# Masks written expert by expert, ScalarE copies for the shared expert, and shorter rounds of first choices

**Trace summary.** The page is one execution under the profiler, slowest core; times in us unless marked ns, Lnnn a source line. Parts: engine busy times, 40 slices in busy tenths (PEclk is TensorE's granted clock), DMA queues, the critical chain, the costliest instruction groups (busy, mean ns, idle before and its releaser), DMA issues.

```text
span 496.9 us, 10143 instructions
## 1 busy us (share of the span) xinstructions
PE 444.0 (89%) x3132; PEld 384.1 (77%) x3133; DVE 260.9 (53%) x827; ACT 258.4 (52%) x604; POOL 233.3 (47%) x253
## 2 busy tenths in 40 slices
PE   6999979989999999999987599959999999999930
PEld 3888845667888865787866589959999999999930
DVE  2156668746666664265688967322333333324396
ACT  2456652136666654456455084414555556555694
POOL 3015666015566564200637777731555565565540
PEclk8999989999999999999999699989999999999985
DMA  9999992112222205700101111132244325413479
GB/s 231 361 367 338 377 322 67 33 26 76 81 76 76 56 17 177 257 1 1 40 25 51 55 45 53 50 93 56 66 118 126 102 79 144 113 48 88 134 278 312
DMA packets 58643, 62.33 MB, mean 125 GB/s; under 512 B 9676, under 2 KB 41055, under 8 KB 58610
## 3 DMA queue, kind: packets, MB, share of 16 engines
q1 hardware_dynamic: 50914, 48.32, 31.7%
q0 software_dynamic: 7168, 12.56, 7.6%
q10 hardware_dynamic: 528, 1.05, 0.7%
HBM read 32.44 MB, written 31.69 MB: 129 GB/s over the span
## 4 chain that ended last, share of the span: by engine, by line
PE 71%; DVE 13%; issue 5%; POOL 5%; DMA 3%; ACT 1%; SPq 0%; POOLq 0%; DVEq 0%; ACTq 0%
PE PS L1679 14%; PE PS L1325 8%; PE PS L1387 5%; POOL rows L611 5%; PE PS L1469 4%; PE PS L1421 4%; PE PS L1595 4%; PE PS L1669 4%; PE PS L1667 4%; PE PS L1668 4%; PE PS L1454 3%; PE PS L1430 2%; PE PS L1456 2%; PE PS L1455 2%; PE PS L1580 2%
## 5 line engine op out<-in xcount | busy, mean ns | idle before, releaser
L622 POOL DMA_INDIRECT back<-grp_y,grp_i x70 | 69.3, 990 | 66.7 <-DVE grp_y L1253 53.0
L611 POOL DMA_INDIRECT rows<-disp,slot x64 | 63.5, 993 | 63.1 <-DVE slot L1081 43.9
L1679 PE MATMUL PS<-w2r,act 128*128 128x128 f32 x640 | 77.7, 275 | 0.0
L1679 PEld LDWEIGHTS PS<-w2r,act 128*128 128x128 f32 x640 | 74.7, 192 | 0.0
L586 POOL DMA_INDIRECT back<-act,blk_i x48 | 46.9, 976 | 51.8 <-DVE act L1024 30.8
L790 ACT ACTIVATE act<-PS,b1r 128x256 f32<-128x256 f32 x160 | 62.6, 473 | 13.5 <-PE PS L1669 13.5
L1253 DVE TENSOR_TENSOR grp_y<-PS,b2r 128x256 f32<-128x256 f32 x40 | 17.0, 424 | 84.8 <-PE PS L1679 84.8
L575 POOL DMA_INDIRECT rows<-disp,slot x32 | 32.1, 1002 | 50.7 <-issue 42.9
L644 ACT ACTIVATE xh<-PS 128x256 fp32r<-128x256 f32 (+1 forms) x48 | 20.1, 418 | 61.7 <-PE PS L1325 61.7
L1667 PE MATMUL PS<-xh,w1h 128*128 128x256 f32 x160 | 48.3, 302 | 0.0
L1669 PE MATMUL PS<-xh,w1l 128*128 128x256 f32 x160 | 45.2, 283 | 0.0
(11 more groups left out here) (258 smaller groups left out, 965.4 us busy)
## 6 DMA issues: line engine op xcount, KB each, us to landing
rows<-zrow SPq DMA_DIRECT2D x32, 260.0 KB, 5.5
grp_x<-rows SPq DMA_DIRECT2D x40, 130.0 KB, 2.9
w_raw<-in_f_gate_up SPq DMA_DIRECT2D x8, 512.0 KB, 7.7
back<-zrow SPq DMA_DIRECT2D x8, 512.0 KB, 8.0
back<-back SPq DMA_DIRECT2D x16, 256.0 KB, 6.2
blk_x<-rows SPq DMA_DIRECT2D x48, 65.0 KB, 1.9
acc<-in_x SPq DMA_DIRECT2D x8, 256.0 KB, 5.6
y0g<-back SPq DMA_DIRECT2D x8, 256.0 KB, 2.8
```

The lines of the kernel that those rows point to most:

```text
L611: gp.indirect_dma_start(rows1, bass.IndirectOffsetOnAxis(ap=slot[:, k, t:t + 1], axis=0), disp[:, t, :], None, bounds_check=E1 * CAP - 1, ...
L622: gp.indirect_dma_start(back, bass.IndirectOffsetOnAxis(ap=grp_i[v % (2 * NX)][:, u:u + 1], axis=0), grp_y[k][:, u, :], None, bounds_check ...
L1679: last = mm(PS[5 + k][:, u * P:(u + 1) * P], act[k][:, c, u * P:(u + 1) * P], w2r[e][:, c, :], start=c == 0, stop=c == C1 - 1)
```

**Old kernel.**

| what | before |
|---|---|
| median of 3 runs | 499.78 us (499.76 to 500.82) |
| the profiled execution | 498.6 us, span 496.9 us |
| TensorE busy | 444.0 us (89%) |
| VectorE busy | 260.9 us (53%) |
| ScalarE busy | 258.4 us (52%) |
| GpSimd busy | 233.3 us (47%) |
| chain that ended last | PE 71%, DVE 13%, issue 5%, POOL 5%, DMA 3% |
| GpSimd's layer 1 scatters (L611) | 64, 63.5 us busy, 993 ns each |
| longest wait of TensorE after 255 us | 5.3 us, for grp_x<-rows |

**Task.**

```python
# layer 0: per-sequence matrix, then top-1 of 16 experts (F = 256) + shared expert
out = jnp.einsum('bnc,bcd->bnd', x, weights[subjects]) + b[subjects][:, None, :]
logits = x @ w_router.T
_, top_idx = jax.lax.top_k(logits, 1)
scores = jax.nn.sigmoid(logits) * mask
...
# layer 1: adapter and layer norm per language, then top-2 of 8 experts (F = 512)
gates = jax.nn.softmax(logits, axis=-1)
mask1 = jax.nn.one_hot(jnp.argmax(gates, axis=-1), nE)
mask2 = jax.nn.one_hot(jnp.argmax(gates * (1.0 - mask1), axis=-1), nE)
pos1 = jnp.cumsum(mask1, axis=0) - mask1
mask1 = mask1 * (pos1 < capacity)
pos2 = jnp.cumsum(mask2, axis=0) - mask2 + jnp.sum(mask1, axis=0, keepdims=True)
mask2 = mask2 * (pos2 < capacity)
...
hmid = jax.nn.silu(jnp.einsum('ech,ehf->ecf', expert_in, w1) + b1[:, None, :])
expert_out = jnp.einsum('ecf,efh->ech', hmid, w2) + b2[:, None, :]
y = jnp.einsum('nec,ech->nh', combine, expert_out)
shared = jax.nn.silu(x @ sw1 + sb1) @ sw2 + sb2
out = y + 0.1 * shared
```

**Patch.** It has three parts. The mask's compare (in `first_max`) runs over the same elements in another order, expert outside and tile inside, so that it writes the mask in its own order and reads the keys in strides. The rounded copy `xh` of the shared expert's features moves from VectorE to ScalarE: a new function `split_high` there waits, copies and signals `s_hi`, on which VectorE waits before it writes `xl`. ScalarE makes the copy for n = 0 at the start of the loop's step 8, those for 1 and 2 after the loop, and the copy for n + 2 after the SiLUs of n. The rounds of layer 1's first choices become 8, 4, 4, 4, 4, 4 and 4 tiles.

```diff
+        s_hi = sem("s_hi")
...
-        round_tiles = [RT] * (NT // RT - 2) + [G] * (2 * RT // G)
+        round_tiles = [RT] * (NT // RT - 3) + [G] * (3 * RT // G)
...
+            def split_high(n):
+                eng.wait_ge(b_xn, n + 1)
+                eng.wait_ge(b_w1, NCH * min(NG - 1 + n, NG))
+                if n >= 2:
+                    eng.wait_ge(s_gu, C1 * (n - 1))
+                cp(xh[n % 2][:, :], featT[:, n * GP:(n + 1) * GP]).then_inc(s_hi, 1)
+
             copy_x1(0)
             for n in range(NG + 2):
+                if n == NG:
+                    split_high(0)
                 if n + 1 < NG:
                     copy_x1(n + 1)
...
             copy_rows(NG - 1)
+            split_high(1)
+            split_high(2)
             for n in range(1, NG):
                 shared1_silu(n)
+                if n + 2 < NG:
+                    split_high(n + 2)
...
                 link(v.tensor_reduce(best, w3(keys), AX.X, ALU.max))
-                link(v.tensor_tensor(out, w3(keys), bc(best.unsqueeze(2), shape), ALU.is_equal))
+                link(v.tensor_tensor(out.rearrange("p i e -> p e i"), w3(keys).rearrange("p i e -> p e i"),
+                                     bc(best.unsqueeze(1), [P, ne, n]), ALU.is_equal))
...
                 f = featT[:, n * GP:(n + 1) * GP]
-                link(v.tensor_copy(xh[n % 2][:, :], f))
+                dve.wait_ge(s_hi, n + 1)
                 v.tensor_tensor(xl[n % 2][:, :], f, xh[n % 2][:, :].bitcast(fp32), ALU.subtract).then_inc(s_sp, 1)
```

**Outcome.** The edit hardly moved the run time (-0.47%).

The changed kernel took 497.29 us (median of 18 runs, 494.22 to 499.14) against 499.66 us for the kernel before on the same chips (median of 18, 496.85 to 501.35). The ratio is 0.9953 with a 95% interval of 0.9935 to 0.9971: 2.35 us faster (1.4 to 3.2 us).

A forecast was written before the change was run, and what follows sets the result against it. The prediction took VectorE's chain to the second choices' slots as the bound, with GpSimd's scatters behind it. Masks 0.77 + 0.4, copies 0.45 + 0.2 (sum 1.8) and layer 0's 0.5 made 2.3 us: 497.5 us, range 496.0 to 499.4.

The forecast's parts named there:

- VectorE's chain to the second choices' slots sets the start of the routed experts: About 254 to 287 us: VectorE runs almost without idle; savings before the second slots reach the end if GpSimd is free.
- The sizes of the mask writes: Layer 1's chain: second choices' mask falls from 1.27 to 0.50 us, 0.77 saved; four small masks save 0.4 in all.
- Layer 0 was sized at 0.5 us: Layer 0's chain has masks of 0.74 us; some are hidden, so their saving was counted as 0.5 us.
- The earlier copy: VectorE's earlier copy of the shared expert's features, replaced by a wait on ScalarE's last normalisation: counted as 0.2 us saved.
- The later copy: VectorE's 0.42 us copy between second choices' mask and ranks, moved to an idle ScalarE: 0.45 us saved with its gap.
- The shorter rounds would free GpSimd 1.6 us earlier, ahead of the second slots: Layer 1's first choices: GpSimd's 6.66 us idle before tile 8 shrinks, so it finishes about 1.6 us earlier, lifting a 1.17 us cut-off.
- No gain or a loss, as the loop's extra ranks and waits on ScalarE push the normalisations later: Layer 1's loop: delay exceeds the masks' saving, time ends at 500.4 us; chances 0.16 within 0.2%, 0.06 slower.
- 1.8 + 0.5 = 2.3 us: Predicted total gain: 1.8 us from masks and copies ahead of the second slots, plus 0.5 us from layer 0's masks.

**Why the prediction was right in size, and where its steps missed.**

The main cause of the measured gain is the order in which the mask is written. With that one instruction changed alone the kernel took 496.12 us against 499.45 (ratio 0.9939, 0.9914 to 0.9964), as much as the whole change gave (0.9953, 0.9935 to 0.9971) within the intervals. The shorter rounds alone gave 1.0013 (0.9984 to 1.0042), and masks and rounds without ScalarE's copies gave 0.9953 (0.9925 to 0.9981), the same as the whole.

**VectorE's chain to the second choices' slots sets the start of the routed experts: right, and shown for added time.** The prediction said that what VectorE saves ahead of those slots reaches the end, if GpSimd is free by then. With the second choices' mask written five times, 5.2 us more on VectorE, the kernel took 6.5 us longer (3.8 to 9.2). For saved time it is shown in the profiles only by its parts, below.

**The sizes of the mask writes: near.** The prediction gave 0.77 us for the second choices' mask and about 0.1 us for each of the four small ones. Measured were 1.27 to 0.61 us, so 0.66 us, and 0.30 to 0.21 us, so 0.36 us for the four.

The Trainium skill, "Vector Engine (DVE) Microarchitecture Reference", section 5.2, lists 1.05 ns per column for three contiguous streams and 1.73 ns where one source hops 4 KiB at every element, so 0.68 ns more. The trace is near that: the new mask reads in strides of 32 bytes and takes 0.61 us where a contiguous operation of 256 elements takes 0.42, 0.74 ns more per element. For a destination alone that steps at every element the same table has up to 2.5 ns, 1.45 ns more, for 4-byte words. The old mask, a bf16 write in strides, cost (1.27 - 0.42) / 256 = 3.3 ns more per element; for it the measurement decides.

**Layer 0 was sized at 0.5 us: probably too small.** Each of its four masks fell from 0.73 to 0.37 us. The prediction took some of them as hidden. TensorE waited for the masks in three of the four rounds, and with layer 0's masks alone changed these waits shrank from 0.59, 0.55 and 1.04 us to 0.23, 0.19 and 0.63 us: 1.13 us. With these masks written three times the kernel took 5.9 us longer (3.1 to 8.7) for 6.0 us of added work, so layer 0 does not hide added time. That all of the 1.13 us reached the end is not shown: layer 0's masks alone gave 0.9982 (0.9954 to 1.001).

**The earlier copy was counted as 0.2 us: nothing.** At step 8 of layer 1's loop VectorE used to copy for 0.63 us; now it waits 0.74 us for ScalarE, whose copy stands behind four normalisations. The wait replaced the work.

**The later copy was counted as 0.45 us: VectorE got it, the end perhaps not all.** From the second choices' scan to their slots the profiles show 4.77 us before (281.35 to 286.12) and 4.36 us after (282.26 to 286.62), 0.41 us less. But in the profile after the change GpSimd was still at the first choices. The slots were written at 286.84 us, and a scatter follows 0.80 us behind its slots in the kernel before (286.30 to 287.10), which makes 287.64; the scatter started at 287.92, behind its own queue. 0.28 us were lost there. With masks and rounds changed and no copies moved, GpSimd idled 1.17 us again ahead of the second choices, so this loss depends on the profile.

**The shorter rounds would free GpSimd 1.6 us earlier, ahead of the second slots: wrong.** This step failed. The idle of 6.66 us before tile 8 did go, but GpSimd then waited 1.51, 2.90 and 2.80 us for the slots of the next rounds. The slots of tile 20 come from the loop's step 9, no earlier than before, and from there 12 scatters run back to back up to the second choices, at 1.28 us each at best. The queue's end is set by tile 20's slots. With the rounds alone changed, GpSimd idled 1.58 us before the second choices instead of 1.17: 0.4 us of room and not 1.6.

Was the room needed? GpSimd leaves 0.30 us between two scatters even when it waits for nothing, so its idle of 1.17 us before the second choices left 0.87 us to gain. VectorE's savings behind tile 8's slots are 0.66 + 0.36 + 0.41 = 1.43 us, so up to 0.56 us could have been cut off with the old rounds. The times do not decide it: with the old rounds the rest of the change gave 0.9969 (0.9941 to 0.9997), with the new ones 0.9953 (0.9935 to 0.9971).

**No gain or a loss, as the loop's extra ranks and waits on ScalarE push the normalisations later: not seen.** The whole gained 2.35 us. With the rounds alone changed, the slots of tile 20 came 31.21 us behind those of tile 0, and 31.31 us before. In the profile of the whole change it was 32.07 us, but there 12 matmuls on that path took 2.91 us in place of 1.58, at half the granted clock.

So the total was right with errors against each other, and partly by luck. In the place of 1.8 + 0.5 = 2.3 us an estimate from single rows has 0.66 + 0.36 in layer 1's masks, 1.13 in layer 0's, and 0.41 - 0.28 = 0.13 from the copy: 2.28 us, against 2.35 us measured (1.4 to 3.2). Its closeness proves little, since whole stretches do not show it: between the slots of tile 0 and the second choices' slots the profile of the whole change has 0.44 us less than the one before, where VectorE's savings add up to 1.43. The 12 matmuls at half the granted clock, 1.3 us longer, stand on that path. From layer 0's first matmul with the sequence matrices to its last slots it has 66.64 us against 66.75.

The split between the layers is therefore not shown. The kernels with the new order in one layer alone gave 0.9982 (0.9954 to 1.001) for layer 0 and 0.9989 (0.9957 to 1.0021) for layer 1, which is too wide. That the masks alone did better than the whole (3.0 us and 2.35 us) is inside the intervals; whether copies or rounds cost a few tenths is open.

**What to carry to other kernels.**

Where an operation transposes between its input and its output, try a contiguous output and an input read in strides: here, with a 2-byte result, the write in strides cost 3.3 ns more per element and the read in strides 0.74 ns. Look for such an instruction on the chain by its neighbours: four operations on the same 256 elements took 0.42 us each and the fifth 1.27 us. Cutting a round shorter helps a queue only if the last rounds' inputs come earlier too; look for the last idle before it runs back to back. To find out whether a saving smaller than the spread of the runs can reach the end, multiply the suspected cost and read the slope. The slope holds for added time; saved time can meet a limit that added time does not, such as the 0.87 us of room here.

**What the runs showed of the hardware that was not expected.**

TensorE's clock falls in different places of the same stretch from profile to profile, and moves them by as much as the change did. The timeline of TensorE with the masks alone changed:

```profile
263.37 0.78 PE L1548 MATMUL PS<-xh,sw1h 128*128 128x512 f32 x1
263.94 0.63 PE L1549 MATMUL PS<-xl,sw1h 128*128 128x512 f32 x1
...
267.55 0.40 PE L1549 MATMUL PS<-xl,sw1h 128*128 128x512 f32 x1
267.78 0.40 PE L1550 MATMUL PS<-xh,sw1l 128*128 128x512 f32 x1
```

These 12 matmuls took from 263.37 to 268.18 us, 4.8 us at a granted clock of 0.60 of full speed on average, where in the kernel before they took 3.0 us (264.43 to 267.48) at 1.00. A wait of 1.53 us had gone before, and in the kernel before one of 1.63 us. The ranks that VectorE needs stand behind these matmuls: it waited 2.32 us for them, where it waited 0.39 us before. In the profile of the whole change the clock fell at another place, from 261.0 to 263.7 us, and the same 12 matmuls ran at 1.00. The 32 matmuls behind TensorE's wait for the first rows show it too:

```profile
332.40 0.66 PE L1325 MATMUL PS<-ident,grp_x 128*128 128x128 f32 x2 [5.27 <-DMA grp_x<-rows]
332.85 6.00 PE L1643 MATMUL PS<-sw,act 128*128 128x128 f32 x32
```

```profile
333.05 0.66 PE L1340 MATMUL PS<-ident,grp_x 128*128 128x128 f32 x2 [6.62 <-DMA grp_x<-rows]
333.50 4.90 PE L1658 MATMUL PS<-sw,act 128*128 128x128 f32 x32
```

The first fence is the timeline before, the second after: the longer wait was followed by the shorter run, 4.90 us in place of 6.00, 1.1 us for the same 32 matmuls. The granted clock was 0.59 there before and 0.74 after. At a granted clock of 1.00 the same number of matmuls of an earlier group took 3.73 us in both kernels. The Trainium skill, "TensorE: Matmul & The Clock Gate", Part 1, says that the array runs at 1.2 GHz when idle and that the point at which it goes to 2.4 GHz varies from run to run of one kernel. These rows fit that, but they come from different kernels, one profile each. A single profile per kernel could therefore not decide a difference of 2 us, and here the ratio over 12 to 18 runs did.
